# Sorted mixture-of-experts: zeros behind each expert's last row, per group, in place of one fill of all areas

### Which function is being tuned?

```python
x = x + 0.5 * _L0_ffn_ref(_layernorm(x), ...)   # stage 0: gated experts
x = x + _L0_attn_ref(_layernorm(x), ...)
x = x + 0.5 * _L0_ffn_ref(_layernorm(x), ...)   # stage 1
x = x + 0.5 * _L1_ffn_ref(x, ...)               # stage 2: relu experts
x = x + _L1_attn_ref(x, ...)
x = x + 0.5 * _L1_ffn_ref(x, ...)               # stage 3
# every expert layer:
w, idx = top_k(x @ gate, 2);  w = softmax(w)
y = sum over the 2 chosen experts e of  w_e * (W2_e @ act(W1_e @ x + b1_e) + b2_e)
```

### What was edited?

Each area becomes 256 rows longer. At the start SP writes only 256 rows of zeros to a DRAM tensor `zeros`, and 256 zero rows behind the last area, for blocks that have no expert. In each of the four groups DVE copies the end of every expert's rows (fmap), and SP copies `zeros` to the 256 rows behind each end, eight DMAs of 128 KB, ahead of the weight loads; the block loads wait for them as well. The scatter of S0 no longer waits for a fill, and the memset on POOL writes 256 columns, not 1792.

```diff
-AREAS = E * CAP // BS + NBLK - 2 * GT * P // BS
+AREA = CAP + BS
@@ dve_place_end
             e.wait_ge(M["off"], g.off_done())
+            e.tensor_copy(fmap[g.p][:, :], offs[:, 3 * E:4 * E]).then_inc(M["map"], 1)
             e.tensor_tensor(nb[:, :], offs[:, 3 * E:4 * E], offs[:, 0:E], ALU.subtract)...
...
-            e.tensor_scalar(rmap[g.p][:, :], bsum[:, :], float(BS), None, ALU.mult)...
+            e.tensor_scalar(rmap[g.p][:, :], bsum[:, :], float(BS), float(E * AREA), ALU.mult, ALU.min)...
@@ pool_scatter
-                if g is S0 and t % CT == 0 and k == 0:
-                    e.wait_ge(s_fill[t // CT], 16 if t // CT < 2 else 32)
@@ gpsimd_program
-            e.memset(qn[:, 0:ZEROS], 0.0).then_inc(s_zero, 1)
+            e.memset(qn[:, 0:BS], 0.0).then_inc(s_zero, 1)
@@ sync_blocks
-            e.wait_ge(M["map"], 2 * g.i + 2)
+            e.wait_ge(M["map"], 3 * g.i + 1)
+            e.wait_ge(s_fill, 16 * (E * g.i + 2))
+            after(e, M["bT"], NBLK * g.i)
+            for x_ in range(E):
+                at_ = e.value_load(fmap[g.p][0:1, x_:x_ + 1], min_val=0, max_val=E * AREA - BS)
+                e.dma_start(xsc[bass.ds(at_, BS), :].rearrange("(p t) d -> p (t d)", p=P),
+                            zeros.rearrange("(p t) d -> p (t d)", p=P)).then_inc(s_fill, 16)
+            e.wait_ge(M["map"], 3 * g.i + 3)
             for n in range(NBLK):
                 load_w(e, ...)
                 if n == XSLOTS - 1:
                     e.wait_ge(s_sc, 16 * 2 * GT * (g.i + 1))
+                    e.wait_ge(s_fill, 16 * (E * (g.i + 1) + 2))
                     for k in range(XSLOTS):
                         load_x_block(e, g, k)
@@ sync
-            fill(0)
+            flat = qn[:, 0:BS]
+            for to in (zeros, xsc[E * AREA:E * AREA + BS, :]):
+                e.dma_start(to.rearrange("(p t) d -> p (t d)", p=P), flat).then_inc(s_fill, 16)
...
-            fill(1)
-            fill(2)
-            e.dma_start(xsc[E * CAP:AREAS * BS, :]..., qn[:, 0:ZEROS]).then_inc(s_fill[2], 16)
```

More of the change, by code:

```diff
@@ L105, in build @@
         b2d = nc.dram_tensor("b2d", (E, D), F32).ap()
-        xsc = nc.dram_tensor("xsc", (AREAS * BS, D), F32).ap()
+        xsc = nc.dram_tensor("xsc", (E * AREA + BS, D), F32).ap()
+        zeros = nc.dram_tensor("zeros", (BS, D), F32).ap()
         ys = nc.dram_tensor("ys", (NBLK * BS, D), F32).ap()
@@ L132, in build @@
         delta, bsum, gd = sb("delta", E), sb("bsum", NBLK), sb("gd", 2 * GT)
+        fmap = [sb(f"fmap{n}", E, mybir.dt.int32) for n in range(2)]
         rmap = [sb(f"rmap{n}", NBLK, mybir.dt.int32) for n in range(2)]
@@ L186, in build @@
         s_row = sem("s_row")
-        s_zero, s_fill = sem("s_zero"), [sem(f"s_fill{n}") for n in range(3)]
+        s_zero, s_fill = sem("s_zero"), sem("s_fill")
         R = sems("route", "stats mv veps rstd xn T xnT logits lg top ids dif th pwe pw O")
@@ L206, in build @@
                        "stats2 mv2 end x VT VTe VO VOe VOo keep")
-        ZEROS = (AREAS - E * CAP // BS) * BS * D // P
         ORDER = (0, 1, 2, 3)
@@ L1514, in dve_place_end @@
             e.wait_ge(M["place"], done + 12)
-            e.scalar_tensor_tensor(out=bsum[:, :], in0=em[:, :], scalar=float(CAP // BS), in1=bsum[:, :], op0=ALU.mult,
+            e.scalar_tensor_tensor(out=bsum[:, :], in0=em[:, :], scalar=float(AREA // BS), in1=bsum[:, :], op0=ALU.mult,
                                    op1=ALU.add).then_inc(M["place"], 1)
             e.wait_ge(M["place"], done + 13)
-            e.tensor_scalar(rmap[g.p][:, :], bsum[:, :], float(BS), None, ALU.mult).then_inc(M["map"], 1)
+            e.tensor_scalar(rmap[g.p][:, :], bsum[:, :], float(BS), float(E * AREA), ALU.mult, ALU.min).then_inc(M["map"], 1)
             for j in range(2):
@@ L1631, in dve_setup @@
             e.wait_ge(s_row, 1)
-            e.tensor_scalar(offs[:, 0:E], cst("iota", 0, E), float(CAP), None, ALU.mult)
+            e.tensor_scalar(offs[:, 0:E], cst("iota", 0, E), float(AREA), None, ALU.mult)
             e.tensor_scalar(upto[:, :], jrow[:, :], bank[0][:, 0:1], None, ALU.is_gt).then_inc(s_setup, 1)
@@ L2196, in load_x_block @@
             after(e, M["bT"], b - XSLOTS + 1)
-            rows = xsc[bass.ds(e.value_load(rmap[g.p][0:1, n:n + 1], min_val=0, max_val=(AREAS - 1) * BS), BS), :]
+            rows = xsc[bass.ds(e.value_load(rmap[g.p][0:1, n:n + 1], min_val=0, max_val=E * AREA), BS), :]
             e.dma_start(xb[b % XSLOTS][:, :], rows.rearrange("(p t) d -> p (t d)", p=P)).then_inc(s_xl[b % XSLOTS], 16)
         def sync_blocks(e, g):
-            e.wait_ge(M["map"], 2 * g.i + 2)
+            e.wait_ge(M["map"], 3 * g.i + 1)
[6 more added lines that the diff above has]
+            e.wait_ge(M["map"], 3 * g.i + 3)
             for n in range(NBLK):
@@ L2235, in _ @@
             e.wait_ge(s_zero, 1)
-            areas = xsc[0:E * CAP, :].rearrange("(e c p r) d -> c p e (r d)", e=E, c=PARTS, p=P)
-            def fill(c):
-                e.dma_start(areas[c], qn[:, 0:CN].unsqueeze(1).to_broadcast([P, E, CN])).then_inc(s_fill[c], 16)
-            fill(0)
+            flat = qn[:, 0:BS]
+            for to in (zeros, xsc[E * AREA:E * AREA + BS, :]):
+                e.dma_start(to.rearrange("(p t) d -> p (t d)", p=P), flat).then_inc(s_fill, 16)
             t0 = tab["m0"].rearrange("(e p) c -> p e c", p=P)
@@ L2249, in _ @@
                             packed[1][:, a + 1024:a + 1536].rearrange("p (e c) -> p e c", e=2)).then_inc(s_tab["m0"], 16)
-            fill(1)
-            fill(2)
-            e.dma_start(xsc[E * CAP:AREAS * BS, :].rearrange("(p r) d -> p (r d)", p=P), qn[:, 0:ZEROS]).then_inc(s_fill[2], 16)
             e.wait_ge(s_setup, 1)
```

### Where does the old version spend its time?

One profiled execution on the slowest core, in us unless ns is written; L12 is line 12 of the kernel. 1 busy time (PEld: TensorE's weight loads), 2 busy tenths in 40 slices (PEclk: granted clock), 3 DMA queues, 4 the chain that ended last, 5 costly groups with the idle time before them and its releaser, 6 DMA issues.

```text
span 1116.4 us, 18262 instructions
## 1 busy us (share of the span) xinstructions
PE 956.5 (86%) x5092; PEld 726.5 (65%) x5092; DVE 789.8 (71%) x3096; ACT 572.0 (51%) x1309; POOL 459.5 (41%) x538
## 2 busy tenths in 40 slices
PE   5769979779788898866998886999899999997994
PEld 3538867667576676755985664885566666666863
DVE  5545687999999999995555953346588776865333
ACT  4326655445444544523764451777566766652531
POOL 2530028888767857844005445002522041032034
PEclk9969985555555555555999888999899999998998
DMA  9845613000140000022773203641100000005952
GB/s 308 300 128 151 202 39 133 13 13 13 41 63 8 13 1 8 13 90 77 209 211 125 87 20 100 184 151 29 34 6 1 1 20 2 1 20 150 248 154 62
DMA packets 63444, 95.66 MB, mean 86 GB/s; under 512 B 12128, under 2 KB 41968, under 8 KB 63216
## 3 DMA queue, kind: packets, MB, share of 16 engines
q1 hardware_dynamic: 46256, 71.94, 22.0%
q0 software_dynamic: 6144, 12.60, 3.8%
q10 hardware_dynamic: 10944, 9.97, 2.6%
HBM read 69.94 MB, written 30.83 MB: 90 GB/s over the span
## 4 chain that ended last, share of the span: by engine, by line
PE 45%; DVE 30%; issue 7%; another core or an unknown queue 5%; POOL 5%; ACT 4%; DMA 2%; SPq 1%; POOLq 0%; ACTq 0%; DVEq 0%
DVE vb L1707 11%; DVE sg L1709 10%; PE bank L764 9%; PE bank L403 8%; PE bank L360 5%; PE bank L416 5%; PE bank L748 5%; PE bank L372 3%; PE bank L738 3%; PE bank L732 2%; PE bank L391 2%; POOL vb L1732 2%; POOL hb L1738 1%; DMA yg<-ys,posg 1%
## 5 line engine op out<-in xcount | busy, mean ns | idle before, releaser
L2066 POOL DMA_INDIRECT yg<-ys,posg x96 | 96.0, 1000 | 150.0 <-PE bank L360 93.9
L1707 DVE MAX8 vb<-sg 128x8 f32<-128x256 f32 x384 | 142.7, 412 | 0.0
L1732 POOL TENSOR_SCALAR vb<-sS,vb 128x256 f32<-128x256 f32 x126 | 115.2, 925 | 65.0 <-DVE vb L1707 61.5
L2051 POOL DMA_INDIRECT xsc<-xnS,posu x96 | 96.0, 1000 | 65.3 <-DVE posu L1481 37.4
L1117 ACT ACTIVATE hb<-sS,negm 128x256 f32<-128x256 f32 x128 | 58.0, 501 | 120.4 <-POOL negm L2082 119.9
L360 PE MATMUL bank<-xnT,ws 128*128 128x512 f32 x192 | 101.1, 656 | 15.5 <-issue 8.5
L403 PE MATMUL bank<-xbT,ws 128*128 128x256 f32 x456 | 113.0, 385 | 0.0
L543 PEld LDWEIGHTS bank<-kn,qn 128*128 128x128 f32 x512 | 106.8, 307 | 0.0
L1709 DVE MATCH_REPLACE8 sg<-vb,sg 128x256 f32<-128x256 f32 x256 | 102.6, 407 | 0.0
L543 PE MATMUL bank<-kn,qn 128*128 128x17 f32 x512 | 101.2, 338 | 0.0
L372 PEld LDWEIGHTS bank<-ws,hb 128*128 128x128 f32 x512 | 68.1, 209 | 47.5 <-issue 36.0
(11 more groups left out here) (226 smaller groups left out, 1910.7 us busy)
## 6 DMA issues: line engine op xcount, KB each, us to landing
ws<-tab_m SPq DMA_DIRECT2D x46, 450.0 KB, 3.6
ws<-tab_m SPq DMA_DIRECT2D x54, 321.0 KB, 3.2
xb<-xsc SPq DMA_DIRECT2D x76, 128.0 KB, 2.9
ys<-ysb ACTq DMA_DIRECT2D x76, 128.0 KB, 3.4
xsc<-qn SPq DMA_DIRECT2D x3, 2048.0 KB, 11.0
pk<-packed SPq DMA_DIRECT2D x1, 3209.0 KB, 10.6
tab_m<-packed SPq DMA_DIRECT2D x5, 512.0 KB
ws<-packed SPq DMA_DIRECT2D x8, 256.0 KB, 4.2
```

Source lines behind the costliest of these rows:

```text
L1707: e.max(m8s[:, m:m + 8], s).then_inc(A["tk"], 1)
L1732: i = e.tensor_scalar(msk[:, n * S:n * S + S], sS[:, s:s + S], m[:, n, TOPK - 1:TOPK], None, ALU.is_ge)
L2051: e.indirect_dma_start(xsc[:, :], at(posu[g.p], t, k), xnS[:, g.tile(t)], None).then_inc(s_sc, 16)
L2066: e.indirect_dma_start(yg[:, y:y + D], None, ys[:, :], at(posg[g.p], t, k)).then_inc(s_g[t % GY], 16)
```

### What were the times without the change?

| what | value |
|---|---|
| time, median of 3 (lowest to highest) | 1115.3 us (1113.48 to 1118.72) |
| profiled execution: its time, its span | 1118.16 us, 1116.4 us |
| PE, DVE, ACT, POOL busy share of the span | 86%, 71%, 51%, 41% |
| DMA share, 30 to 40 us / 50 to 60 us | 1.06 / 0.42 |
| zero fill: SP DMAs, bytes | 3 of 2048 KB, 1 of 896 KB |
| ACT idle from 47.73 us, releaser not named | 6.52 us |

### Faster or slower?

Slower: a run takes 1.1% more time than it did.

| | before | after |
|---|---|---|
| median (lowest to highest), ten runs each | 1117.01 us (1113.48 to 1120.94) | 1129.08 us (1127.4 to 1132.35) |
| profiled execution: time, span | 1118.16, 1116.4 us | 1127.37, 1125.6 us |
| PE, DVE, ACT, POOL busy us | 956.5, 789.8, 572.0, 459.5 | 957.7, 789.5, 572.6, 459.3 |
| HBM written | 30.83 MB | 28.08 MB |

The change makes the kernel slower by 1.12% (ratio 1.0112, interval 1.0092 to 1.0133), 12.1 us between the medians; the two profiled executions differ by 9.2 us. Every engine works as long as before, and fewer bytes are written. What has grown is waiting.

The account below looks back on a forecast made before the run. The prediction took ACT's wait on the scatters to hold the start (gain about 0) and SP's in-order issue to bind at S3's head: 1115.3 + 5.5 + 0.5, about 1121.3 us, between 1114 and 1126.

Parts of the forecast that it names:

- The fill at the start is not what D0 waits for, so its end stays: Start, D0: ACT's wait was put down to the run of scatters, not the fill; gain about 0.
- the rival reading: D0: the fill's traffic causes ACT's waits of 6.52 and 15.05 us; 1099.7 us; faster by over 0.5% had chance 0.14.
- the run of scatters makes ACT wait: D0: ACT's 15.05 us wait comes from the scatters, which go at POOL's own pace; D2's 16.26 us wait cited.
- In S0 and S1 the eight issues hide: Heads of S0 and S1: block loads wait for something later than SP's issue, so eight more issues cost nothing.
- In S2 they hide behind the slots that D2 frees: Head of S2: block loads wait for something later than SP's issue, so eight more issues cost nothing.
- In S3 the issues lie on the path and all that follows moves: Head of S3: eight more SP issues leave 5.5 us on the path; blocks, gathers and D3 move with it.
- The issue of eight: Head of S3: eight issues with register loads take about 8.5 us, at about 1.05 us each.
- The start ahead of the weights: Head of S3: the fills can start some 3 us earlier than the weight loads did.
- PE restarts at a lower clock, 0.5 us: Head of S3: PE idles over 8 us and may start at half clock, another 0.5 us or so.

### Why was the prediction wrong?

The direction was right and the size was not: 6.0 us were forecast, 12.1 us came (1117.01 to 1129.08 us). **The main cause is SP's time to issue eight fills, in order, ahead of the loads that S3 and S2 wait for.** A kernel that zeroes all areas once, in the first attention where SP idles, and keeps the eight fills of S0 alone takes 1120.19 us; with S3's eight fills put back it takes 1129.75 us, and with a sixteenth of their bytes still 1130.2 us. S3's share of the 12.1 us is 9.1 us by the traces; the rest is put down to S2. Two steps failed: S2's issues, put at nothing, and the size of S3's.

- *The fill at the start is not what D0 waits for, so its end stays.* Right in outcome. The DMA share from 40 to 58 us fell from 0.65 to 0.15, ACT's waits in D0 went from 21.6 to 25.3 us, and the first block of S0 started at 91.0 us instead of 90.4 us. So the rival reading, that both waits go with the fill's traffic (1099.7 us), falls. That the run of scatters makes ACT wait, as the prediction had it, was not tested.
- *In S0 and S1 the eight issues hide.* Right. S0's block loads went out 4.3 us later, but its first block stayed within 0.6 us; S1's block loads moved from 520.12 to 520.86 us, and SP still waited 14.0 us for the scatter ahead of them (20.2 us before).
- *In S2 they hide behind the slots that D2 frees.* Wrong: the wait there was too short to hide them. Before the change SP waited for a slot only once, for 3.0 us, ahead of the last of its six weight loads (696.3 us); the other gaps between them were SP's own slow instructions, 0.70 us each toward the end of the scatters. Those instructions held up the fills just as much: four of eight were out at 690.76 us, and all six weight loads had still to follow. The 3.0 us wait went, and the block loads came 5.0 us later. S2's fills put back alone, into the kernel that zeroes once, cost 6.8 us. What of this is left at the end of the changed kernel is less sure. In its profiled execution, faster than all ten timed ones, the delay is 4.0 us early in the attention behind S2 and 0.2 us near its end. In the two kernels that zero once and keep S2's own fills most of it stays: S3's head comes 6.0 us later than without them in one, and 7.1 us in the other, where 2.9 us stood already at the first scatter of S2. So S2's share is only bounded: nothing in the profiled execution, some 3 us between the medians (12.1 less 9.1), 6.8 us where S2's fills alone were put back.
- *In S3 the issues lie on the path and all that follows moves.* Right in mechanism, mis-sized: 5.5 us forecast, 9.1 us measured. The issue of eight was put at 8.5 us, from the six weight loads' 6.31 us; it took 13.3 us. Those 6.31 us run from the first DMA's start to the last one's end and hold five register loads, not six, so they stand for 1.2 us an issue, not 1.05. A fill takes 1.26 us (its DMA instruction alone 0.50 us, a weight load's 0.33 us), which makes 10.1 us, and some 3 us more go to a second stretch of slow instructions. The start ahead of the weights was right: 3.2 us. The weight loads, now past the slow stretch, took 6.9 us instead of 8.0. 13.3 - 3.2 - 1.1 is 9.0 us.
- *PE restarts at a lower clock, 0.5 us.* It did, with no effect that can be seen: after 11.44 us of idle time the granted clock was 0.50 from 1032 to 1037 us, the lower of its two levels (1.2 and 2.4 GHz), where before the change, after 2.99 us of idle time, it was 1.00 from 1023 to 1033 us. But the first block and the end of the span are both 9.2 us late.

The Trainium skill, "DMA: Bandwidth & Descriptors" (section "Issuing engines are not separate DMA queues"), says that the time a sequencer spends to start a DMA is usually small beside the DMA itself. At the head of S3 it was not small: a block load of 128 KB took SP 1.1 us and landed 2.1 us after its issue (median), and the issues add up where landings overlap: eight fills of 8 KB each held SP for 11.81 us, as long as eight of 128 KB.

### What carries over to other kernels?

An in-order issuing engine is a resource like any other: count its instructions at the head of each stage, here 1.1 us for a load at a looked-up address and 1.26 us for a DRAM-to-DRAM copy, and ask what stands behind them in its program. Taking nearly 7 MB of writes out of a stretch with DMA at 1.06 bought nothing here, as no engine on the chain waited for them, while 24 copies of 128 KB put ahead of the loads of S1 to S3 cost 1%. What must be zeroed fits where the issuing engine idles: filling all areas once in the first attention, with fills per group in S0 alone, cost 0.29% beside the kernel before (interval 0.05% to 0.54%). No run put the fills behind the weight loads or on another engine.

### What did the runs show of the hardware?

- The issue of a DMA costs SP time by its kind, not its bytes: 0.50 us for DRAM to DRAM at 8 KB and at 128 KB alike, 0.33 us for DRAM to SBUF at 128 KB and at 321 KB. The load of an address register took 0.27 us; the Trainium skill, "Runtime: NRT & Kernel Launch" (section "Instruction fetch mechanics"), has about 200 ns for the load of one register; the time here is a third longer.
- Toward the end of POOL's scatters of S2 (672.85 to 690.76 us, the last scatter at 687.06 us) SP needed 0.70 us for nearly every instruction, and ACT stood still. In D0 ACT stood still too until some 3 us after the last scatter, with a DMA share of 0.20. Why is open: no run took the scatters away.
